# Two-layer conditioned attention on eight cores: conditioning turned by plain transposes, the mask product on 128 rows, one norm on GpSimd, a new order of the pieces

## What was changed

The conditioning rows are turned by four plain transposes of 128 columns and summed over their four strips on VectorE, where TensorE did both in products with a matrix of sums. The product that adds layer 0's mask works on 128 rows (127 of them zero) where it had one. The norm in front of layer 1 (`c_norm`) is applied by GpSimd and no longer by VectorE. WARM_UP and FILL are smaller, and the whole table START and the banks are new. Cut: the rest of START, the banks, the list of semaphores.

```diff
--- before.py
+++ after.py
@@ -34,7 +34,7 @@
-WARM_UP = 68
+WARM_UP = 60
...
@@ START: the step of each piece, by tile @@
     "pe": dict(
...
-        x_t0=(8, 17, 23, 57),
-        k0=(13, 27, 49, 66),
-        q0=(18, 28, 37, 76),
-        v0=(34, 58, 87, 110),
-        cond=(46,),
-        out0=(129, 151, 158, 186),
-        x_t1=(156, 174, 190, 214),
-        k1=(164, 191, 209, 225),
-        q1=(165, 197, 205, 233),
-        film1=(120,),
-        scores=(181, 213, 230, 245),
-        film_t1=(140,),
-        v1=(176, 196, 219, 255),
-        y_t1=(288, 298, 306, 311),
...
+        x_t0=(5, 13, 16, 41),
+        k0=(10, 25, 42, 75),
+        q0=(17, 28, 35, 103),
+        v0=(19, 55, 68, 107),
+        cond=(54,),
+        out0=(120, 138, 172, 190),
+        x_t1=(147, 165, 195, 226),
+        k1=(157, 181, 207, 240),
+        q1=(166, 180, 204, 235),
+        film1=(121,),
+        scores=(177, 198, 228, 249),
+        film_t1=(148,),
+        v1=(156, 215, 245, 254),
+        y_t1=(270, 289, 303, 309),
...
     "dve": dict(
...
-        b_norm=(106, 115, 136, 161),
-        c_norm=(152, 170, 187, 210),
-        z_stats=(3, 6, 12, 16),
-        z_norm=(5, 14, 19, 25),
-        cond_silu=(10,),
-        mask1=(31,),
-        x1=(138, 159, 172, 192),
-        c_stats=(141, 162, 179, 198),
-        c_mv=(146, 166, 182, 200),
-        k1=(175, 201, 217, 231),
-        scores0_max=(189, 224, 235, 252),
-        film1=(167,),
...
+        b_norm=(93, 113, 137, 173),
+        z_stats=(1, 6, 8, 21),
+        z_norm=(4, 11, 14, 29),
+        cond_silu=(32,),
+        mask1=(153,),
+        x1=(128, 145, 179, 197),
+        c_stats=(132, 149, 182, 212),
+        c_mv=(136, 152, 183, 213),
+        k1=(170, 192, 219, 247),
+        scores0_max=(184, 205, 239, 262),
+        film1=(175,),
...
     "act": dict(
...
-        x_t0=(9, 22, 32, 63),
-        cond=(7,),
-        x_t1=(160, 180, 193, 222),
-        q1=(178, 208, 216, 242),
...
+        x_t0=(7, 20, 23, 57),
+        cond=(27,),
+        x_t1=(151, 171, 199, 231),
+        q1=(174, 188, 210, 243),
...
     "pool": dict(
...
-        v1=(211, 218, 237, 272),
-        c_rstd=(148, 169, 184, 206),
-        bias_v1=(177, 188, 199, 223),
-        x1_bias=(171, 195, 203, 279),
...
+        c_norm=(144, 161, 191, 222),
+        v1=(196, 232, 257, 274),
+        c_rstd=(139, 154, 185, 217),
+        bias_v1=(69, 202, 225, 242),
+        x1_bias=(158, 261, 308, 313),
...
 FILL = {
-    "k0": (22, 0, 0, 0),
-    "out0": (0, 7, 0, 0),
-    "y_t1": (0, 8, 0, 0),
-    "out1": (0, 0, 0, 2),
+    "k0": (14, 0, 0, 0),
+    "y_t1": (0, 8, 3, 0),
 }
 NO_FILL = (0,) * TILES
 
@@ -263,12 +261,12 @@
         film_e = [sb(f"film_e{n}", [P, 2 * HALVES, SEQS]) for n in range(2)]
         film = [sb(f"film{n}", [P, 2, HALVES, SEQS]) for n in range(2)]
         cond_tanh, cond_silu = (sb(n, [SEQS, E]) for n in ("cond_tanh", "cond_silu"))
-        cond_t, chunk_sum = sb("cond_t", [P, CHUNKS, CHUNK_ROWS]), sb("chunk_sum", [P, SEQS])
+        cond_t = sb("cond_t", [P, CHUNKS, CHUNK_ROWS])
         ident, functions = sb("ident", [P, P]), sb("functions", [1, 1])
         head_of, quad_of, quad_mask = sb("head_of", [P, HH]), sb("quad_of", [P, QUAD]), sb("quad_mask", [P, HH, DH])
         parity = sb("parity", [P, 2])
         ones_bf = sb("ones_bf", [P, P], BF16)
-        mask0_i, mask0_row = sb("mask0_i", [1, SEQS * T], I32), sb("mask0_row", [1, SEQS * T], BF16)
+        mask0_i, mask0_row = sb("mask0_i", [1, SEQS * T], I32), sb("mask0_row", [P, SEQS * T], BF16)
         mask1_rest = sb("mask1_rest", [SEQS, T])
         mask1_parts, mask1_rows = sb("mask1_parts", [SEQS, PIECES, T], BF16), sb("mask1_rows", [P, SEQS * T], BF16)
         bias_v1 = sb("bias_v1", [P, SEQS, D])
...
@@ -409,11 +407,9 @@
             def turned_film(layer):
 
                 pe.wait_ge(film_row_ready[layer], 1)
-                pe.wait_ge(chunk_sum_ready, 1)
                 take(f"film_t{layer}", 0, film_ready[layer])
                 for j in range(2 * HALVES):
-                    mm = pe.matmul(bank(f"film_t{layer}", 0)[:, j * SEQS:(j + 1) * SEQS], film_row[layer][:, j * P:(j + 1) * P], chunk_sum[:, :],
-                                   start=True, stop=True)
+                    mm = pe.transpose(bank(f"film_t{layer}", 0)[:, j * P:(j + 1) * P], film_row[layer][:, j * P:(j + 1) * P], ident[:, :])
                 mm.then_inc(film_t_ps[layer], 1)
 
 
@@ -442,8 +438,8 @@
                     if t == 0:
                         pe.wait_ge(mask0_ready, 1)
                         pe.wait_ge(wk0_in, 16)
-                    pe.matmul(bank("k0", t)[:, 0:D].rearrange("p (h n) -> p h n", h=HALVES), ones_bf[0:1, :],
-                              mask0_row[0:1, t * P:(t + 1) * P].unsqueeze(1).to_broadcast([1, HALVES, P]),
+                    pe.matmul(bank("k0", t)[:, 0:D].rearrange("p (h n) -> p h n", h=HALVES), ones_bf[:, :],
+                              mask0_row[:, t * P:(t + 1) * P].unsqueeze(1).to_broadcast([P, HALVES, P]),
                               start=True, stop=False, skip_group_check=True)
                     by_channel(bank("k0", t), x_t[:, t, :, :], wk[0], fresh=False).then_inc(k0_ps, 1)
                 for t in turn(step, start["q0"]):
@@ -638,11 +634,13 @@
 
             def prepare_film(layer):
 
-                ps = bank(f"film_t{layer}", 0)[:, 0:2 * HALVES * SEQS].rearrange("p (j s) -> p j s", s=SEQS)
+                strips = bank(f"film_t{layer}", 0).rearrange("p (j k r) -> p j r k", k=CHUNKS, r=CHUNK_ROWS)[:, :, 0:SEQS, :]
                 dve.wait_ge(film_t_ps[layer], 1)
                 dve.wait_ge(first_in, 16)
-                done(dve.tensor_tensor(film_e[layer][:, :, :], ps, column(f"emb_b{layer}", 0, 2 * HALVES).unsqueeze(2).to_broadcast([P, 2 * HALVES, SEQS]),
-                                       ALU.add))
+                done(dve.tensor_reduce(film_e[layer][:, :, :], strips, AX.X, ALU.add))
+                settle()
+                done(dve.tensor_tensor(film_e[layer][:, :, :], film_e[layer][:, :, :],
+                                       column(f"emb_b{layer}", 0, 2 * HALVES).unsqueeze(2).to_broadcast([P, 2 * HALVES, SEQS]), ALU.add))
                 done(dve.tensor_scalar(film_half[layer][:, :, :].rearrange("p g h -> p (g h)"),
                                        column(f"film_scale{layer}", 0, 2 * HALVES), FILM_PART[layer], None, ALU.mult))
                 settle()
@@ -668,6 +666,7 @@
                 dve.tensor_tensor(mask1_parts[:, 2, :], mask1_rest[:, :], mask1_parts[:, 1, :], ALU.subtract).then_inc(mask1_ready, 1)
 
             dve.memset(ones_bf[:, :], 1.0).then_inc(ones_ready, 1)
+            done(dve.memset(mask0_row[:, :], 0.0))
             done(dve.memset(v1[:, :, :, :, :, :].rearrange("p t s q o c -> p (t s q o c)"), 0.0))
             settle()
             for o in range(2):
@@ -684,14 +683,14 @@
                     dve.bn_stats(stats["z"][:, t, :], x_tile(t)).then_inc(stats_done["z"], 1)
                     dve.wait_ge(stats_done["z"], t + 1)
                     dve.bn_aggr(mv["z"][:, t, :], stats["z"][:, t, :]).then_inc(mv_done["z"], 1)
-                for s, dst, src in (("z", xn, x_tile), ("b", yn, y0_tile), ("c", xn, x_tile), ("e", yn, y1_tile)):
+                for s, dst, src in (("z", xn, x_tile), ("b", yn, y0_tile), ("e", yn, y1_tile)):
                     for t in turn(step, start[f"{s}_norm"]):
                         dve.wait_ge(rstd_done[s], t + 1)
                         dve.tensor_scalar(dst[:, t, :], src(t), mv[s][:, t, 0:1], rstd[s][:, t, :], ALU.subtract, ALU.mult
                                           ).then_inc(norm_done[s], 1)
                 for _ in turn(step, start["mask0"]):
                     dve.wait_ge(mask0_in, 16)
-                    dve.tensor_scalar(mask0_row[:, :], mask0_i[:, :], 1.0, -HIDDEN, ALU.is_equal, ALU.mult).then_inc(mask0_ready, 1)
+                    dve.tensor_scalar(mask0_row[0:1, :], mask0_i[:, :], 1.0, -HIDDEN, ALU.is_equal, ALU.mult).then_inc(mask0_ready, 1)
                 for _ in turn(step, start["cond_silu"]):
                     dve.wait_ge(cond_tanh_ready, 1)
                     dve.scalar_tensor_tensor(cond_silu[:, :], cond_tanh[:, :], 1.0, cond_sb[:, :], ALU.add, ALU.mult).then_inc(cond_silu_ready, 1)
@@ -699,9 +698,6 @@
                     dve.wait_ge(cond_t_ps, 1)
                     dve.tensor_scalar(cond_t[:, :, 0:SEQS], bank("cond_t", 0)[:, 0:CHUNKS * SEQS].rearrange("p (k s) -> p k s", s=SEQS), 0.5, None,
                                       ALU.mult).then_inc(cond_t_ready, 1)
-                    dve.wait_ge(ident_ready, 1)
-                    dve.tensor_reduce(chunk_sum[:, :], ident[:, :].rearrange("p (k r) -> p r k", r=CHUNK_ROWS)[:, 0:SEQS, :], AX.X, ALU.add
-                                      ).then_inc(chunk_sum_ready, 1)
                 for t in turn(step, start["k0_max"]):
                     dve.wait_ge(k0_ps, t + 1)
```

(153 more changed lines are left out.)

## What the kernel has to compute

```python
# layer 0; src_mask (64, 64) int
xn = layernorm(x) * norm_scale + norm_bias
q, k, v = xn @ Wq + bq, xn @ Wk + bk, xn @ Wv + bv
k = where(src_mask == 1, -inf, k); v = where(src_mask == 1, 0, v)
q = softmax(q, over the head's 16 channels); k = softmax(k, over tokens)
attn = einsum('bhse,bhsd->bhed', k, v)
y = einsum('bhtd,bhed->bhte', q, attn)
scale, shift = split(silu(emb) @ film_emb_W + film_emb_b)
h = layernorm(y) * (1 + scale) + shift
x = x + silu(h) @ film_out_W + film_out_b
# layer 1; src_mask (64, 64) float
xn = layernorm(x) * norm_w + norm_b
q, k = xn @ q_w + q_b, xn @ k_w + k_b
att = softmax(q k^T + (1 - src_mask) * -1e6, over keys)
v = (xn @ v_w + v_b) * src_mask
y = att v
scale, shift = split(silu(emb) @ emb_w + emb_b)
return x + silu(layernorm(y) * (1 + scale) + shift) @ out_w + out_b
```

## Baseline

| | before |
|---|---|
| time, median of 3 runs (lowest to highest) | 74.05 us (74.04 to 74.16) |
| time of the profiled execution | 73.99 us |
| its span on the slowest core | 72.1 us |
| busy TensorE / VectorE / ScalarE / GpSimd | 65.7 / 55.3 / 46.7 / 34.4 us |
| granted clock of TensorE in 40 slices | 9 (90% or more) in each |
| store of one output tile, issue to landing | 1.8 us |

### One profiled run, no edit

How to read it: one execution, slowest core, us unless ns; L and a number is a source line. 1 busy time by engine, 2 the same in 40 slices (tenths; PEclk the granted TensorE clock), 3 DMA queues, 4 the chain that set the end, 5 groups by cost and what they waited for, 6 DMA issues and landing times.

```text
span 72.1 us, 2298 instructions; the slowest of 8 cores (71.6 to 72.1 us)
## 1 busy us (share of the span) xinstructions
PE 65.7 (91%) x867; PEld 53.5 (74%) x867; DVE 55.3 (77%) x159; ACT 46.7 (65%) x143; POOL 34.4 (48%) x75
## 2 busy tenths in 40 slices
PE   3999699968999999999999969999999999998950
PEld 3999597837976496659677749997988889865820
DVE  2955489999568989969978879949899985796240
ACT  0260708709782862979569834796699899999900
POOL 5733453853324464066639499994033037464000
PEclk9999999999999999999999999999999999999999
DMA  0999999997970000000000000000000000000224
GB/s 1 275 159 242 321 275 288 286 295 236 341 298 8 10 0 0 0 0 9 0 0 5 0 0 9 0 0 0 0 9 0 0 9 0 9 0 0 73 73 145
DMA packets 2092, 6.09 MB, mean 84 GB/s; under 512 B 409, under 2 KB 1049, under 8 KB 1698
## 3 DMA queue, kind: packets, MB, share of 16 engines
q1 hardware_dynamic: 1504, 4.25, 20.5%
q10 hardware_dynamic: 578, 1.71, 7.7%
HBM read 5.41 MB, written 0.52 MB: 82 GB/s over the span
## 4 chain that ended last, share of the span: by engine, by line
PE 44%; DVE 23%; POOL 8%; DMA 8%; issue 7%; ACT 3%; SPq 1%; POOLq 1%; DVEq 0%; ACTq 0%
PE psum L395 11%; DMA by_seq_sb<-in_by_seq 8%; PE psum L574 6%; PE psum L590 4%; PE psum L541 4%; PE psum L381 4%; PE psum L387 4%; PE psum L605 3%; POOL c_rstd L853 3%; DVE xn L690 3%; DVE yn L690 2%; PE psum L562 2%; ACT h L930 2%; DVE c_stats L777 2%; POOL b_rstd L853 2%
## 5 line engine op out<-in xcount | busy, mean ns | idle before, releaser
L921 ACT ACTIVATE x_t<-psum,first_sb 128x128 f32<-128x128 f32 x16 | 6.4, 454 | 4.9 <-PE psum L381 4.9
L395 PE MATMUL psum<-x_t,w_sb 128*128 128x128 f32 x64 | 8.1, 277 | 0.0
L395 PEld LDWEIGHTS psum<-x_t,w_sb 128*128 128x128 f32 x64 | 7.5, 192 | 0.2 <-issue 0.2
L951 ACT ACTIVATE k_e<-psum,k_shift 128x64 f32<-128x64 f32 x16 | 4.8, 314 | 3.3 <-DVE k_shift L717 3.3
L422 PE MATMUL psum<-ones_bf 128*128 128x128 bf16 x68 | 5.9, 271 | 1.1 <-DVE ones_bf L670 1.1
L930 ACT ACTIVATE h<-psum,film 128x64 f32<-128x64 f32 x16 | 5.2, 405 | 2.7 <-DVE film L654 1.9
L896 POOL TENSOR_TENSOR v<-v,bias_v 128x512 f32<-128x512 f32 x4 | 4.8, 1197 | 4.4 <-ACT v L980 4.4
L422 PEld LDWEIGHTS psum<-ones_bf 128*128 128x128 bf16 x68 | 5.7, 128 | 1.1 <-DVE ones_bf L670 1.1
L980 ACT ACTIVATE v<-psum,first_sb 64x128 f32<-64x128 f32 x16 | 4.9, 360 | 1.4 <-PE psum L541 1.3
L796 DVE TENSOR_REDUCE scores_max<-psum 128x8 f32<-128x512 f32 x8 | 5.3, 680 | 0.0
L801 DVE TENSOR_TENSOR scores<-psum,scores_max 128x512 f32<-128x512 f32 x8 | 5.2, 682 | 0.1
(11 more groups left out here) (128 smaller groups left out, 168.6 us busy)
## 6 DMA issues: line engine op xcount, KB each, us to landing
film_w_sb<-in_film_w SPq DMA_DIRECT2D x2, 1024.0 KB, 9.5
w_sb<-in_w SPq DMA_DIRECT2D x1, 1024.0 KB, 10.1
wo_sb<-in_wo ACTq DMA_DIRECT2D x1, 640.0 KB, 9.1
x_rest_sb<-in_x_rest SPq DMA_DIRECT2D x1, 384.0 KB, 5.4
wq_sb<-in_wq ACTq DMA_DIRECT2D x1, 384.0 KB, 7.1
wv_sb<-in_wv ACTq DMA_DIRECT2D x1, 384.0 KB, 7.7
out<-x_rest_sb SPq DMA_DIRECT2D x3, 128.0 KB, 1.8
wk_sb<-in_wk ACTq DMA_DIRECT2D x1, 256.0 KB, 3.3
```

The source lines that it names most:

```text
L395: mm = pe.matmul(dst[:, c], weights[:, k, c], x_t[:, k, :], start=(fresh and k == 0), stop=(k == HALVES - 1), skip_group_check=not fresh)
L921: ins = act.activation(x_t[:, t, half, :], ps[:, half * P:(half + 1) * P], ACT.Identity, bias=column(f"norm_bias{layer}", half), scale=col ...
```

## Forecast, written ahead of the run

TensorE was taken to bound the kernel from about 17 to 62 us. Rows at 46.2 us, then 31.4 less about 1, gave a 76.6 us span; with 1.9 outside and 0.5 for the clock, 79.0 us, range 76.3 to 81.3.

## On the chip

Run time went up by 9.5%.

| | before | after |
|---|---|---|
| time, median (lowest to highest) | 74.10 us (74.04 to 74.31) | 81.04 us (80.95 to 81.25) |
| ratio to before, 95% interval | | 1.0949 [1.0925, 1.0974] |
| span of the profiled execution | 72.1 us | 78.8 us |
| busy TensorE / VectorE / ScalarE / GpSimd | 65.7 / 55.3 / 46.7 / 34.4 us | 66.3 / 54.4 / 46.8 / 39.0 us |
| first score product (mask rows) begins | 40.7 us | 44.5 us |

The account below looks back on a forecast made before the run.

Parts of the forecast that it names:

- The main cause: Layer 1's mask split behind tile 1's statistics: twelve row copies at 0.635 us each come too late for the first scores.
- 31.4 - 1 + 0.5 = 30.9 us: Behind the first scores: 31.4 us of work as before, about 1 us less for fills and old waits, 0.5 us added.
- The wait: TensorE at the first scores: arrival at about 39.5 us, mask rows there at 46.2 us, some 6.7 us waited.
- The split was priced at the 2.4 us: Layer 1's mask split on VectorE, after statistics at about 33.5 us: 2.4 us, as it held VectorE before.
- The landing of 1.8 us: Behind the twelve copies' 8.5 us of issues: about 1.8 us, taken from the output's stores, until the rows are there.
- an idle TensorE that comes back slower: TensorE behind its wait: 0.5 us added, from warm-up products at 0.087 us against 0.07 us for fills.
- fill products left out and old waits: Behind the first scores: about 1 us off the 31.4 us; fourteen fewer fills were counted as 1.0 us.
- nearly gap-free: TensorE's work on the chain that ended last, about 17 to 62 us, with GpSimd and VectorE between: it bounds the kernel.
- The gain in front: Before about 17 us: no VectorE wait for tanh, mask split moved away, fewer fills; 1.5 to 3 us of earlier work.
- the strongest other outcome: Copies issued faster, or scores late enough for the rows: only front gains stay, 72.8 us; chance of faster 0.07.
- the norm and the products cost about what they replace: Norm on GpSimd frees VectorE; K=128 mask product and plain transposes cost about what they replace; no size given.

## Looking back

### Why the prediction was right in direction and time, and which of its terms were mis-sized

**The main cause was foreseen.** The split of layer 1's mask into three parts on VectorE was moved to directly behind the statistics of tile 1, 24 steps ahead of the first scores, and twelve row copies are issued behind it one after another. They took 0.635 us each, 8.2 us in all with the gaps between them (35.1 to 43.3 us), and had landed for scores at 44.5 us; TensorE had reached them at 39.5 us and could pass nothing else. With the split alone put back early in the changed kernel (VectorE's step 103 where the change has 153) it took 74.78 us, a ratio of 1.0043 to before instead of 1.0949; with the split alone put late in the kernel before, 80.60 us, a ratio of 1.0829. The forecast was 79.0 us and the measured time 81.04, inside the stated range of 76.3 to 81.3.

**That the total came so near is partly luck.** Its terms were off by more, and in both directions. The first scores came 1.7 us sooner than forecast (44.5 against 46.2 us), and what follows them in the trace took 34.3 us (78.8 - 44.5) where 31.4 - 1 + 0.5 = 30.9 us were counted, 3.4 us more.

**The wait was smaller than forecast.** The prediction said 6.7 us; it was 4.98. It had placed TensorE at the scores at 39.5 us, which is what the trace shows (39.53), and the statistics of tile 1 at 33.5 us (33.87). The split was priced at the 2.4 us it had taken before, but took 1.13 us (33.97 us to the first issue at 35.10). The landing of 1.8 us was taken from the output's stores, where it runs from the start of an issue, and was added behind the end of the last one, so 0.6 us of issue was counted twice: the last copy's issue began at 42.7 us and the scores 1.8 us later, and in the kernel with the wait filled the trace gives 1.75 us from there to the landing.

**The clock was the large miss.** The prediction added 0.5 us for an idle TensorE that comes back slower. After the 5 us without work its granted clock was 0.50 from 44.5 to 50.5 us, the lower of its two levels, 1.2 GHz, and full again afterwards: sixteen products of layer 1's projections that take 1.99 us at the full clock took 3.71 us. With 84 products of ones in the wait the clock stayed full and the time fell to 78.65 us, although the copies came no sooner: a ratio of 1.0547 instead of 1.0949, or 3.0 us, give or take 0.5; by the medians it is 2.7 us and in the traces 2.8 us behind the first scores (34.3 against 31.5 us), between five and six times the term. The Trainium skill, "TensorE: Matmul & The Clock Gate", section "What's actually happening", has the clock at 1.2 or 2.4 GHz by how busy the engine has lately been; the trace agrees, 0.50 behind the idle stretch and 1.00 in the same stretch when it was filled. The evidence used, warm-up products of 0.087 us against fills of 0.07 us on average, spreads a slow beginning over 68 products: from 2 to 5 us of the kernel before, 12 or 13 of them stand in each microsecond, and 19 from 5 us on.

**Nothing was gained behind the scores.** The prediction took 1 us off what follows them, for fill products left out and old waits. It was 31.4 us in the kernel before (72.1 - 40.7), 32.1 us with the split early (72.5 - 40.4), and with the wait filled and the clock full 31.5 us (76.8 - 45.3). One reason is a reading of the trace before. The prediction had TensorE's work nearly gap-free on the chain that ended last from about 17 to 62 us. It stands there from 16.4 to 26.4 us and from 43.2 to 62.2 us; in the 16.8 us between, the chain runs through VectorE, ScalarE and GpSimd without one piece of TensorE's. And of the 39 fill products two stand on the chain, for 0.11 us. From that chain before (start us, us, what):

```profile
25.48 0.88 PE psum L387 x4
26.37 0.02 issue
26.39 0.04 DVE v L730
...
41.92 1.13 DVE xn L690
43.06 0.14 issue
43.19 0.41 PE psum L381 x2
...
67.86 0.11 PE psum L377 x2
```

A fill product off the chain can leave without a gain. With the split early, TensorE was busy for 62.9 us against 65.7 us before, in a span of 72.5 against 72.1 us. No run took the fill products alone away.

**The gain in front faded.** The prediction counted 1.5 to 3 us of earlier work. In the changed kernel layer 1's statistics were 2.5 us ahead for tile 0 (31.2 against 33.7 us) and 3.4 us for tile 1 (33.9 against 37.3), but TensorE was at the first scores only 1.2 us ahead (39.5 against 40.7), and the statistics of tile 2, at 40.41 against 40.72 us and not behind the wait, were 0.3 us ahead. That gain doesn't reach the end either: the changed kernel with the split early was at its scores at 40.4 us and ended 0.3 us later than before by the ratio. So the strongest other outcome that the prediction named, 72.8 us with the copies in time, was wrong in size as well: with the copies in time the rest of the change is worth a loss of 0.3 us (0.1 to 0.5 by the interval), and no gain.

**That the norm and the products cost about what they replace held, roughly.** The norm took 1.22 us on GpSimd in the changed kernel and 0.40 to 1.12 us on VectorE before; with the split early, putting it back on VectorE changed nothing measurable (ratios 1.0055 and 1.0043). The four products that add layer 0's mask were busy for 1.1 us on one row and on 128, and the plain transposes of the conditioning for 1.2 us where the products had been busy for 1.9 us.

The loss adds up, in ratios times 74.1 us: wait 0.0504, or 3.7 us (1.0547 less 1.0043), clock 0.0402, or 3.0 us, everything else 0.0043, or 0.3 us; in all 7.0 us. The first two shares carry an uncertainty of 0.5 us that they exchange between them. The wait is worth less than its 4.98 us because TensorE had come to it 0.9 us sooner than in the kernel with the early split (39.5 against 40.4 us), where the split itself holds VectorE ahead of layer 1 (27.0 to 27.9 us); what is left, 4.1 against 3.7 us, is inside that uncertainty.

**What stays open.** Where the rest of the change gives back what it gains in front. In the kernel with the early split the chain that ended last goes from 38.3 to 50.6 us through VectorE and GpSimd, not TensorE, and the last tile's statistics come at 48.1 us, 3.2 us later than before (44.9); with the norm back on VectorE the chain goes through TensorE again from 45.0 us on (after 2.9 us of ScalarE and VectorE, 1.2 us of issue and two operations of layer 1's keys), and the kernel takes as long. No other piece was tried by itself. Nor were fewer or larger copies of the mask tried, which might shorten the 8.2 us themselves.

### What to carry to other kernels

When a piece moves in a static order, follow it to its last consumer, through the queue that carries its results: count the transfers and multiply by what one issue takes in the trace, add the landing once, from the start of the last issue, and set that against the time left until the consumer. Here a stall of TensorE of 5 us was paid twice, once as the wait and once in the clock behind it, where 6 us of work went at half the clock and cost 2.7 to 3.0 us; look for that behind a stall of this length, and if the wait can't be avoided, fill it. Before counting removed fill products as a gain, see whether they stand on the chain that ends last.

### What the runs showed of the hardware that was not expected

- SyncE's copies of one row of 1 KB from SBUF to SBUF took 0.635 us each to issue, as the median of every run (the longest of a run 0.73 to 0.83 us), whether the core's transfers moved 236 to 341 GB/s (15.2 to 21.6 us, before) or nearly nothing (from 35.1 us on, after). The last one landed 1.75 us after its issue began.
- Behind the same kind of wait the clock did not stay low for the same time on every core. In one execution of the changed kernel the granted clock from 44.5 to 50.5 us was 0.50 on core 0 and 0.72 on cores 1 and 3, though TensorE had waited 5.09 us on both of these and 4.98 us on core 0. What follows the first scores took 34.3 us on core 0 and 33.0 and 33.1 us on the other two; with the wait filled it took 31.5 to 31.7 us on all eight cores.
- VectorE's split of the mask, five operations on 8 x 64 elements, took 2.4 us before and 1.13 us after. Three of the five ran before beside GpSimd operations on 128 x 256 that had begun up to 0.15 us earlier: the first cast took 0.62 us (from 12.93 us) beside one of 0.62 us (from 12.88 us), and 0.22 us after. A GpSimd operation on 128 x 1 of 0.64 us (34.40 us, after) did not lengthen the two operations beside it (0.21 and 0.18 us). The norm on VectorE likewise took 1.12 us beside a GpSimd operation of 1.04 us (41.86 us) and 0.41 us at other times. The Trainium skill, "Trainium Architecture — The Big Picture", section "What this means for kernel authors", says that these two engines share a pair of ports which one of them locks; the longer durations agree, though no run here took GpSimd's operation away.
- A subtract and multiply by two per-row values on 128 x 256 f32 took 1.22 to 1.27 us on GpSimd each time, three times VectorE's 0.41 us. The Trainium skill, "GPSIMD Engine Reference", section "4.1 Engine selection", calls one-input operations there roughly line-rate; this trace doesn't agree for this form.
